# Row sums of an attention: the last addition of a chunk moves from TensorE to GpSimd

## The edit

GpSimd adds the second half's two operands onto the first half's, in place, once all four are there. TensorE waits for that too and sums only the joined operands. The last chunk of each group, which has one half, stays as it was. The slots of the halves and what GpSimd waits for before it writes them stay the same.

```diff
+    JOINED = [2 * HALVES[:m].count(2) for m in range(N + 1)]
...
+            def join_halves(m):
+                pool.wait_ge(halves_done, ADDED[m + 1])
+                for pair in range(2):
+                    joined = halves[:, (4 * m + pair) % SUMS, :]
+                    nc.gpsimd.tensor_tensor(joined, joined, halves[:, (4 * m + 2 + pair) % SUMS, :],
+                                            ALU.add).then_inc(halves_joined, 1)
...
                 if 0 <= m < N and HALVES[m] == 2:
                     add_halves(m, 1)
+                    join_halves(m)
...
             def sums(m):
                 u = m // SPAN
                 pe.wait_ge(halves_done, ADDED[m + 1])
+                at_least(pe, halves_joined, JOINED[m + 1])
...
-                for half in range(HALVES[m]):
-                    for j in range(HG):
-                        last = add(j, slice(0, P), halves[:, (4 * m + 2 * half + j // 2) % SUMS, :],
-                                   first_of_span(m) and half == 0, last_of_span(m) and half == 1)
+                for j in range(HG):
+                    last = add(j, slice(0, P), halves[:, (4 * m + j // 2) % SUMS, :],
+                               first_of_span(m), last_of_span(m) and HALVES[m] == 2)
```

More of the change, by code:

```diff
@@ L1324, in cross_attention_1 @@
             t.sem, ("shift_chain", "shift_ready", "change_ready", "factor_done"))
-        s_done, exp_done, v_used, halves_done, sums_used = map(
-            t.sem, ("s_done", "exp_done", "v_used", "halves_done", "sums_used"))
+        s_done, exp_done, v_used, halves_done, halves_joined, sums_used = map(
+            t.sem, ("s_done", "exp_done", "v_used", "halves_done", "halves_joined", "sums_used"))
         total_scaled, total_done, norm_chain = map(t.sem, ("total_scaled", "total_done", "norm_chain"))
```

## The computation

```python
q = _ln((x @ Wq + bq).reshape(b, s1, H, HD), qn_w, qn_b)
kv = jnp.concatenate([y_main @ Wk + bk, y_main @ Wv + bv], axis=-1)
...
k = _ln(kv[..., :HD], kn_w, kn_b)
v = kv[..., HD:]
...
s = jnp.einsum('bhqd,bhkd->bhqk', q, k) * SCALE
p = jax.nn.softmax(s, axis=-1)
return jnp.einsum('bhqk,bhkd->bhqd', p, v)
```

## The kernel as it stood

| | |
|---|---|
| median of 3 runs | 1817.29 us (1815.18 to 1819.25) |
| the profiled execution, its own time and its span | 1820.15 us, 1818.4 us |
| TensorE (PE) busy in the span | 1673.2 us, 92% |
| VectorE (DVE) | 1181.9 us, 65% |
| ScalarE (ACT) | 1157.8 us, 64% |
| GpSimd (POOL) | 443.1 us, 24% |
| the additions of halves on GpSimd (L1417) | 120, 1303 ns each |

### Its profile

How to read it: one execution, slowest core, us unless ns; L and a number is a source line. 1 busy time by engine, 2 the same in 40 slices (tenths; PEclk the granted TensorE clock), 3 DMA queues, 4 the chain that set the end, 5 groups by cost and what they waited for, 6 DMA issues and landing times. The chain is left out here.

```text
span 1818.4 us, 32506 instructions
## 1 busy us (share of the span) xinstructions
PE 1673.2 (92%) x10402; PEld 1297.7 (71%) x10402; DVE 1181.9 (65%) x2772; ACT 1157.8 (64%) x2333; POOL 443.1 (24%) x333
## 2 busy tenths in 40 slices
PE   7799999999999999999989999879999999884665
PEld 5588888888888888888875847467777777552332
DVE  5767777667777677777630621557777777538977
ACT  5788888788888788888841411136666666526824
POOL 1111111111111121111100000025555465510920
PEclk9999999999999999999999999979999999995557
DMA  5300000000000000000036043132222222630000
GB/s 199 102 1 7 6 3 6 6 3 6 6 3 6 6 3 6 6 3 3 4 107 233 1 143 123 24 82 71 74 66 72 65 71 69 212 128 30 2 1 12
DMA packets 54418, 89.41 MB, mean 49 GB/s; under 512 B 9633, under 2 KB 19369, under 8 KB 53682
## 3 DMA queue, kind: packets, MB, share of 16 engines
q1 hardware_dynamic: 53746, 87.65, 15.8%
q10 hardware_dynamic: 576, 0.52, 0.1%
HBM read 60.88 MB, written 0.52 MB: 34 GB/s over the span
## 5 line engine op out<-in xcount | busy, mean ns | idle before, releaser
L338 PE MATMUL cross_pc_ps<-layer_ctx_hl,cross_pt_hi 128*128 128x512 f32 x1024 | 370.0, 401 | 1.4 <-DVE cross_pt_lo L580 1.4
L663 POOL TENSOR_TENSOR cross_squares<-cross_squares 64x512 f32<-64x512 f32 x128 | 165.9, 1296 | 738.1 <-ACT cross_squares L445 738.1
L340 PE MATMUL cross_pc_ps<-layer_ctx_hl,cross_pt_lo 128*128 128x256 f32 x1024 | 286.8, 280 | 0.0
L597 DVE CUSTOM_DVE_ANT_0 cross_probs<-cross_s_ps,cross_rrms 128x512 f32<-128x512 f32 x256 | 166.8, 689 | 121.3 <-ACT cross_rrms L457 118.0
L580 DVE TENSOR_TENSOR cross_pt_lo<-cross_t_ps,cross_pt_hi 128x512 fp32r<-128x512 f32 x256 | 177.1, 692 | 102.3 <-ACT cross_pt_hi L475 95.4
L1961 DVE TENSOR_REDUCE cross_chunk_max<-cross_ps 128x1 f32<-128x512 f32 (+1 forms) x256 | 172.0, 687 | 86.0 <-PE cross_ps L1561 84.0
L338 PEld LDWEIGHTS cross_pc_ps<-layer_ctx_hl,cross_pt_hi 128*128 128x128 f32 x1024 | 192.8, 188 | 46.2 <-ACT cross_pt_hi L475 1.6
L475 ACT ACTIVATE cross_pt_hi<-cross_t_ps 128x512 fp32r<-128x512 f32 x256 | 152.3, 595 | 110.9 <-PE cross_t_ps L327 110.9
L1712 ACT ACTIVATE cross_probs<-cross_ps 128x512 f32<-128x512 f32 x256 | 145.4, 596 | 83.6 <-PE cross_ps L1591 77.3
L340 PEld LDWEIGHTS cross_pc_ps<-layer_ctx_hl,cross_pt_lo 128*128 128x128 f32 x1024 | 193.5, 189 | 4.1
L464 ACT ACTIVATE cross_probs<-cross_probs,cross_negmax 128x512 f32<-128x512 f32 x256 | 182.9, 715 | 1.9 <-DVE cross_rowsum L609 1.9
(11 more groups left out here) (391 smaller groups left out, 3483.6 us busy)
## 6 DMA issues: line engine op xcount, KB each, us to landing
cross_stacks<-cross_k_hi SPq DMA_DIRECT2D x256, 64.0 KB, 2.0
cross_stacks<-cross_k_lo SPq DMA_DIRECT2D x128, 64.0 KB, 2.0
queries_wq<-in_wq SPq DMA_DIRECT2D x4, 1024.0 KB, 7.5
queries_raw<-in_ctxT SPq DMA_DIRECT2D x8, 512.0 KB, 4.9
queries_raw<-in_ctx SPq DMA_DIRECT2D x8, 512.0 KB, 4.1
layer_rows_w<-in_wo SPq DMA_DIRECT2D x4, 1024.0 KB, 9.3
layer_wide_w<-in_wq_s SPq DMA_DIRECT2D x4, 1024.0 KB, 12.9
layer_rows_w<-in_wo_s SPq DMA_DIRECT2D x1, 4096.0 KB
```

Source lines behind the costliest of these rows:

```text
L338: nc.tensor.matmul(pc_ps[:, q, :], pt_hi[:, q, cols], ctx_hl[:, tile, :], start=(tile == 0), stop=False)
L340: last = nc.tensor.matmul(pc_ps[:, q, 0:CD], pt_lo[:, q, cols], ctx_hl[:, tile, 0:CD], start=False, stop=(tile == NT - 1))
L597: nc.vector.tensor_tensor_reduce(out=probs[:, ch, q, :], in0=s_ps[:, q, :], in1=rrms[:], scale=1.0, scalar=LOWEST, op0=ALU.mult, op1=ALU.m ...
L663: nc.gpsimd.tensor_tensor(squares[:, 0, :], squares[:, 0, :], squares[:, 1, :], ALU.add).then_inc(added, 1)
```

## A guess before measuring

TensorE was taken as the limit between 1230 and 1560 us. A gain of 8.5 us at some 17 places less 4 us lost at 11 closing steps gave 4.5 us net: 1812.8 us, 1806 to 1818 in 8 of 10 cases.

## Timing with the edit

New time over old: 0.9984, so close to no change.

The changed kernel took 1816.9 us (median of 20 runs, 1810.91 to 1821.94), the kernel before 1819.22 us beside it (20 runs, 1815.18 to 1823.2). The ratio is 0.9984, with a 95% interval of 0.9976 to 0.9991. By the ratio that is 2.9 us less, between 1.6 and 4.4; the two medians differ by 2.3 us. One of the 20 runs of the kernel before that stand beside the experiments took 3306.81 us at a mean granted clock of 0.48; the ratios leave it out.

A forecast was written before the change was run, and what follows sets the result against it.

The forecast's parts named there:

- TensorE is the limit and GpSimd has room: Between 1230 and 1560 us: TensorE busy 320.36 of 330 us, GpSimd 181.63, so 70 us of further additions fit.
- some 17 places: Even steps, first closing step of each head group and the tail: 0.5 us saved per chunk, 8.5 us in all.
- At most 0.1 us to be had at a closing step: At the other 11 or so steps, key transposes wait for VectorE's first maximum; at best 0.1 us is gained.
- The join holds the change of the shifts: At 11 span-closing steps the change waits for GpSimd's join; maximum and transposes come 0.35 us later, 4 us lost.
- The shared path: VectorE's L1983, two SBUF operands, took 1.01 us and ended with GpSimd's first addition; read as a path both share.
- the case that nothing is shared in this way: Whole kernel, if VectorE and GpSimd share no such path: 9.5 us gained, 1808 us.
- The way to a slower kernel: Joins also hold the normalised keys (L1953) in some 16 steps, losing 0.9 us: 1823 us; chance of slower 0.08.

## Looking back

### Why the prediction was right in its mechanism and wrong in its sizes

The forecast was 1812.8 us, 4.5 us less than the 1817.29 us that three runs of the kernel before had given; the measured ratio of 0.9984 (interval 0.9976 to 0.9991) makes it 2.9 us less, and the medians, 1816.9 and 1819.22 us, differ by 2.3 us. The likeliest outcome I gave, faster by over 0.2%, is not the one that the ratio names (0.16%).

**The main cause of the measured time.** Taking half of the sums off TensorE, with nothing put on GpSimd, made the kernel 0.40% faster (ratio 0.9960) and its key and score steps 8.1 us shorter (322.0 to 313.9 us over 27 steps). GpSimd's joins (its additions of the second half onto the first) give 6.1 of the 8.1 back: they delay operations of VectorE with two SBUF operands, for which TensorE waits in the 11 steps that close a span and form a change of the shifts. That change took 0.82 us instead of 0.42 in eight of them, and the shift parts, the operation of 8 columns that ends the work on a new shift, 1.10 instead of 0.17 us in three. With the joins put in and TensorE's work left as it was, the same steps took 326.3 us, 4.3 more than before. Both gain and loss are thus measured separately.

**TensorE is the limit and GpSimd has room: right.** The profiles of the changed kernel name no wait of TensorE for GpSimd between 1230 and 1610 us; steps between closings fell from 11.45 to 11.02 us.

**0.5 us a chunk where nothing else holds TensorE up, at some 17 places, 8.5 us in all: too large.** Eight passes fewer shortened a step by 0.43 us (the record of a set of sums went from 1.07 to 0.64 us), and in those 27 steps only 13 took the whole of it: 5.6 us. The other 4 of my 17 stood in the tail behind them, for which I had claimed the full saving. The tail of the changed kernel shows no gain: from the last transposes of the keys to the output projection 39.1 us before, 40.3 and 39.1 us in two profiles of the changed kernel. In the first the granted clock was 0.66 over the last 10 us before the projection (0.83 in the kernel before), and in the second, at 1.00, the projection waited 2.7 us more after its sums were done, by the code for the load of the output bias. With the sums alone that stretch took 38.0 us at a granted clock of 0.99, so even that gain may be in part the clock's.

**At most 0.1 us to be had at a closing step: too small.** With the sums alone a closing got shorter by 0.23 us. I had taken the slack from the end of the record of the shifts' change to the start of the next maximum (0.13 us), but with the sums alone the maximum began 0.33 us after the change had begun, 0.08 us before its record ended.

**The join holds the change of the shifts, 0.35 us at 11 closings, 4 us: right in kind, wrong in count and size.** The operation ended 0.41 us later, as computed, but the slack took 0.23 of it, and 8 closings lost 0.18 us each against before, 1.4 us in all. The three others were missed: there it was the shift parts that met the join, since VectorE arrives late with a group's reciprocals to do, and each lost 0.70 us, 2.1 in all. I had read one closing step and taken it for all eleven. The sum of 3.5 us came near the 4 of the forecast by luck: the two errors cancel.

**The shared path: right.** An operation on two SBUF operands waits till a GpSimd addition ends, and one with an operand in PSUM doesn't (the normalised keys took their usual 0.69 us in the middle of a join). The Trainium skill's page "SBUF — State Buffer", section "Who interferes with whom", has this as an exclusive lock: a VectorE instruction with two SBUF inputs contends with a GpSimd instruction that reads SBUF, and the second to come is blocked. The traces agree, with 0.17 us becoming 1.10 us. By the forecast for the case that nothing is shared in this way the kernel would have taken 9.5 us less; without joins it took 8.6 us less by the medians (1811.25 against 1819.87 us).

**The way to a slower kernel, joins that also hold the normalised keys in some 16 steps: did not come.** That operation took 0.69 us with and without a join.

### What to carry to other kernels

Before moving additions to an idle GpSimd, list the VectorE operations with two SBUF operands that will run beside them, and look whether anything waits for one: an operation of 8 columns can then cost a whole addition of 512. Look at every kind of step in a period and not at one, because which operation meets which addition changes from step to step. With half of the joins put a step later the kernel took 1816.73 us against 1816.9 for the changed one: some meetings were gone and others had come, so measure a new order step by step too.

### What the runs showed that I had not expected

- VectorE does not always get in between two GpSimd instructions in a row. With the joins of odd chunks a step later, an operation of 8 columns took 3.00 us, through the rest of GpSimd's scaling of the totals (1.28 us) and two whole additions behind it (2.49 us for both); in the changed kernel such a one was let in after a single addition (1.00 us).
- A saving on the limiting engine and a cost off it are not additive: over the 27 steps the halved sums alone gave -8.1 us, the joins alone +4.3 us, and both together -2.0 us, not -3.8. The 1.8 us between are the 0.23 us that fewer sums alone gave at each of the eight closings with a held change (12.14 us); with the joins these took 12.55 us with the full and with the halved sums, as TensorE waited for VectorE in both.
- The matmuls of one chunk's values took 1.94 us at a granted clock of 1.00 (2.4 GHz) and 3.64 us at one of 0.50 (1.2 GHz), in two executions of one kernel.
